# A fused attention kernel whose LayerNorm rows are normalised on ScalarE instead of VectorE

## The diff under test

VectorE keeps the statistics of all 20 LayerNorms. Of the 20 normalisations, 13 go to ScalarE: norms 1 and 2 of the four blocks of layer 0, and norm 0 of blocks 2, 4, 5, 6 and 7. ScalarE computes scale times x plus shift, two instructions of 128x128 for each norm, and GpSimd works out the shift, with two more small instructions (`neg_mean` and `shift`) of 128x2 for each. Seven norms stay on VectorE. The steps of the chain are moved: norm 1 and norm 2 come 1 to 2 steps later, and in block 4 and the blocks of the third list norm 0 and the query projection of layer 1 come half a step to 2 steps later; the statistics for norm 0 of layer 1 stay at step 11, or go from 11.5 to 12.5. One semaphore for finished norms becomes two, one for each engine.

```diff
--- before.py
+++ after.py
@@ -43,8 +43,9 @@
 
 
 CHAIN = {
-    0: (1, 1.5, 3, 4, 5, 6, 8, 9, 11, 12, 13, 14),
-    1: (1, 2, 4, 5.5, 6, 7.5, 8, 9.5, 11.5, 13, 15, 16.5),
+    0: (1, 1.5, 3, 4, 5, 7.5, 8, 10.5, 11, 12, 13, 14),
+    4: (1, 1.5, 3, 4, 5, 7.5, 8, 10.5, 11, 13.5, 14, 15),
+    1: (1, 2, 4, 5.5, 6, 8.5, 9, 11.5, 12.5, 15, 15.5, 17),
     3: (1, 1.5, 3, 4, 5, 6) + 6 * (0,),
 }
 
...
+
+
+def by_act(k, t):
+
+    layer, _b = BLOCKS[k]
+    return k >= 2 and k != AT_BLOCK[(1, 0)] if t == 0 else layer == 0
...
@@ -99,7 +106,7 @@
         add(s + 1, "proj_k", k, 0)
         add(s + 1, "split_k", k, 0)
         if layer == 0:
-            add(s + (2 if k > 1 else 0.5), "norm", k, 0)
+            add(s + (2.5 if k > 1 else 0.5), "norm", k, 0)
         add(s + 2, "proj_k", k, 1)
         add(s + 2, "split_k", k, 1)
         if layer == 0:
...
         e = PER_BLOCK * (k + 1)
-        steps = CHAIN[3 if layer else 0 if k in (0, 4) else 1]
+        steps = CHAIN[3 if layer else k if k in (0, 4) else 1]
         (out0, out1, heads, proj, stats1, norm1, stats2, norm2, stats_q, norm_q, x_q, proj_q) = [e + n for n in steps]
         add(out0, "out_t", k, 0)
...
+NORMED = {}
+STATS = [task[1:] for task in ORDER if task[0] == "stats"]
+for _kind, _k, _t in [task for task in ORDER if task[0] == "norm"]:
+    NORMED[_k, _t] = sum(by_act(*q) == by_act(_k, _t) for q in NORMED)
...
         var_eps = [sb(f"var_eps{i}", [128, QT]) for i in range(NM)]
+        neg_mean = [sb(f"neg_mean{i}", [128, QT]) for i in range(NM)]
+        shift = [sb(f"shift{i}", [128, QT]) for i in range(NM)]
         rstd = [sb(f"rstd{i}", [128, QT]) for i in range(NM)]
...
         k_split, q_split = sem("k_split"), sem("q_split")
-        stats_done, rstd_done, norm_done = sem("stats_done"), sem("rstd_done"), sem("norm_done")
+        stats_done, rstd_done = sem("stats_done"), sem("rstd_done")
+        normed_by = [sem("normed_by_dve"), sem("normed_by_act")]
...
+
+        def wait_normed(eng, k, t):
+
+            eng.wait_ge(normed_by[by_act(k, t)], NORMED[k, t] + 1)
...
                     elif kind == "stats":
                         pool.wait_ge(stats_done, NTH[task] + 1)
                         link(nc.gpsimd.tensor_scalar(var_eps[NTH[task] % NM][:, :], moments[NTH[task] % NM][:, :, 1], EPS, None, ALU.add))
-                        nc.gpsimd.tensor_tensor(rstd[NTH[task] % NM][:, :], var_eps[NTH[task] % NM][:, :], neghalf[:, :], ALU.pow).then_inc(rstd_done, 1)
+                        m = NTH[task] % NM
+                        if by_act(k, t):
+                            nc.gpsimd.tensor_scalar(neg_mean[m][:, :], moments[m][:, :, 0], -1.0, None, ALU.mult).then_inc(g_step, 1)
+                            chain[0] += 1
+                            link(nc.gpsimd.tensor_tensor(rstd[m][:, :], var_eps[m][:, :], neghalf[:, :], ALU.pow))
+                            nc.gpsimd.tensor_tensor(shift[m][:, :], neg_mean[m][:, :], rstd[m][:, :], ALU.mult).then_inc(rstd_done, 1)
+                        else:
+                            nc.gpsimd.tensor_tensor(rstd[m][:, :], var_eps[m][:, :], neghalf[:, :], ALU.pow).then_inc(rstd_done, 1)
                     elif kind == "norm" and t == 2:
                         layer, b = BLOCKS[k]
-                        pool.wait_ge(norm_done, NTH[task] + 1)
+                        wait_normed(pool, k, 2)
...
                         layer, b = BLOCKS[k]
                         if NTH[task] == 0:
                             pool.wait_ge(small_in, 48)
-                        pool.wait_ge(norm_done, NTH[("norm", k, 0)] + 1)
+                        wait_normed(pool, k, 0)
                         if layer == 1:
...
+                    elif kind == "norm" and by_act(k, t):
+                        layer, b = BLOCKS[k]
+                        dst, m = norm_target(k, t), NTH["stats", k, t] % NM
+                        src = z if (layer == 0 and t == 2) else res[:, b, :, :]
+                        act.wait_ge(rstd_done, NTH["stats", k, t] + 1)
+                        if t == 0:
+                            old = [q for q in JOB if q[0] == "x_t" and BLOCKS[q[1]][0] == layer and NTH[q] < NTH[("x_t", k, 0)]]
+                            if old:
+                                act.wait_ge(filled, JOB[old[-1]] + 1)
+                        if layer == 0 and t == 1 and b:
+                            act.wait_ge(ffn0_added, b)
+                        for i in range(QT):
+                            ins = nc.scalar.activation(dst[:, i, :], src[:, i, :], ACT.Identity, bias=shift[m][:, i:i + 1], scale=rstd[m][:, i:i + 1])
+                        ins.then_inc(normed_by[1], 1)
...
                         layer, b = BLOCKS[k]
                         src = z if (layer == 0 and t == 2) else res[:, b, :, :]
                         if layer == 0 and t == 2:
-                            dve.wait_ge(norm_done, NTH[("norm", k, 1)] + 1)
+                            wait_normed(dve, k, 1)
                         else:
                             res_writers(dve, k, t)
                         m = NTH[task] % NM
                         if NTH[task] >= NM:
-                            dve.wait_ge(norm_done, NTH[task] - NM + 1)
+                            wait_normed(dve, *STATS[NTH[task] - NM])
                         for i in range(QT):
                             ins = nc.vector.bn_stats(bn[m][:, i, :], src[:, i, :])
                         link(ins)
                         for i in range(QT):
                             ins = nc.vector.bn_aggr(moments[m][:, i, :], bn[m][:, i, :])
                         ins.then_inc(stats_done, 1)
-                    elif kind == "norm":
+                    elif kind == "norm" and not by_act(k, t):
                         layer, b = BLOCKS[k]
-                        dst, m = norm_target(k, t), NTH[task] % NM
+                        dst, m = norm_target(k, t), NTH["stats", k, t] % NM
                         src = z if (layer == 0 and t == 2) else res[:, b, :, :]
-                        dve.wait_ge(rstd_done, NTH[task] + 1)
+                        dve.wait_ge(rstd_done, NTH["stats", k, t] + 1)
                         if t == 0:
...
                         if layer == 0 and t == 1 and b:
                             dve.wait_ge(ffn0_added, b)
                         for i in range(QT):
                             ins = nc.vector.tensor_scalar(dst[:, i, :], src[:, i, :], moments[m][:, i, 0:1], rstd[m][:, i:i + 1],
                                                           ALU.subtract, ALU.mult)
-                        ins.then_inc(norm_done, 1)
+                        ins.then_inc(normed_by[0], 1)
...
                     elif kind == "max_x":
-                        dve.wait_ge(norm_done, NTH[("norm", k, 1)] + 1)
+                        wait_normed(dve, k, 1)
...
                 elif kind == "x_t":
                     layer, b = BLOCKS[k]
-                    pe.wait_ge(norm_done, NTH[("norm", k, 0)] + 1)
+                    wait_normed(pe, k, 0)
```

More of the change, by code:

```diff
@@ L740, in _ @@
                         ins.then_inc(stats_done, 1)
-                    elif kind == "norm":
+                    elif kind == "norm" and not by_act(k, t):
                         layer, b = BLOCKS[k]
-                        dst, m = norm_target(k, t), NTH[task] % NM
+                        dst, m = norm_target(k, t), NTH["stats", k, t] % NM
                         src = z if (layer == 0 and t == 2) else res[:, b, :, :]
-                        dve.wait_ge(rstd_done, NTH[task] + 1)
+                        dve.wait_ge(rstd_done, NTH["stats", k, t] + 1)
                         if t == 0:
-                            before = [q for q in JOB if q[0] == "x_t" and BLOCKS[q[1]][0] == layer and NTH[q] < NTH[("x_t", k, 0)]]
-                            if before:
-                                dve.wait_ge(filled, JOB[before[-1]] + 1)
+                            old = [q for q in JOB if q[0] == "x_t" and BLOCKS[q[1]][0] == layer and NTH[q] < NTH[("x_t", k, 0)]]
+                            if old:
+                                dve.wait_ge(filled, JOB[old[-1]] + 1)
                         if layer == 0 and t == 1 and b:
```

## What the kernel has to compute

```python
def _layernorm(x, axis=-1, eps=1e-05):
    m = jnp.mean(x, axis=axis, keepdims=True)
    v = jnp.var(x, axis=axis, keepdims=True)
    return (x - m) / jnp.sqrt(v + eps)
...
    # end of _L0_ffn_ref: yn is what layer 0 adds to x
    mu = jnp.mean(y, axis=-1, keepdims=True)
    var = jnp.var(y, axis=-1, keepdims=True)
    yn = (y - mu) * jax.lax.rsqrt(var + 1e-05) * ln_g + ln_b
...
    x = x + _L0_xattn_ref(ctx_1024, ctx_1024, _layernorm(x, axis=-1), ...)
    x = x + _L0_ffn_ref(_layernorm(x, axis=-1), ...)
    x = x + _L1_xattn_ref(_layernorm(x, axis=-1), ctx_1024, ctx_1024, mask_1x1xSxS2_ik0, ...)
    x = x + _L1_ffn_ref(_layernorm(x, axis=-1), ...)
```

## Where the time went without the edit

| what | value |
|---|---|
| time, median of 3 runs | 322.39 us (322.09 to 325.82) |
| profiled execution, its own time | 321.15 us |
| its span in the trace | 319.2 us |
| granted TensorE clock, mean | 0.957 |
| PE matmul busy | 268.7 us (84%) |
| VectorE busy | 254.3 us (80%) |
| ScalarE busy | 216.5 us (68%) |
| GpSimd busy | 101.6 us (32%) |
| waits of ScalarE's exponential for `st` from TensorE | 45.8 us in 102 waits |
| chain that ended last | PE 55%, DVE 15%, DMA 8%, ACT 7%, issue 7%, POOL 5% |

### One profiled run, no edit

How to read it: one execution, slowest core, us unless ns; L and a number is a source line. 1 busy time by engine, 2 the same in 40 slices (tenths; PEclk the granted TensorE clock), 3 DMA queues, 4 the chain that set the end, 5 groups by cost and what they waited for, 6 DMA issues and landing times.

```text
span 319.2 us, 14654 instructions
## 1 busy us (share of the span) xinstructions
PE 268.7 (84%) x6218; PEld 181.2 (57%) x6218; DVE 254.3 (80%) x685; ACT 216.5 (68%) x457; POOL 101.6 (32%) x218
## 2 busy tenths in 40 slices
PE   3219899989987999999999989989999998876522
PEld 1103376666755666767676656777677655643311
DVE  5208989988987998888999989987798996474772
ACT  3003179878885887777788878887667868793543
POOL 6836917303740772254235001643010001000100
PEclk9999789999999999999999999999999999999655
DMA  4614894820352065136024500252200000000000
GB/s 135 165 54 142 185 293 131 156 66 5 114 115 80 6 176 128 55 98 151 10 57 149 105 5 4 103 102 58 67 5 4 4 4 3 21 3 2 0 16 18
DMA packets 20374, 23.90 MB, mean 75 GB/s; under 512 B 2358, under 2 KB 17622, under 8 KB 19542
## 3 DMA queue, kind: packets, MB, share of 16 engines
q1 hardware_dynamic: 19484, 22.25, 27.1%
q10 hardware_dynamic: 826, 0.72, 0.9%
HBM read 13.38 MB, written 9.37 MB: 71 GB/s over the span
## 4 chain that ended last, share of the span: by engine, by line
PE 55%; DVE 15%; DMA 8%; ACT 7%; issue 7%; POOL 5%; ACTq 1%; SPq 1%; DVEq 0%; POOLq 0%
PE st L891 18%; PE pv L945 13%; PE sm L891 11%; PE side L891 9%; DVE masked L718 3%; DMA qst<-q_scratch 3%; ACT probs L590 3%; DMA q_scratch<-q_parts 2%; DVE row_max L715 2%; DMA qst<-max_rows 2%; PE side L1031 2%; ACT o_raw L597 1%; ACTq L367 1%; DVE bn L736 1%; DVE y L853 1%
## 5 line engine op out<-in xcount | busy, mean ns | idle before, releaser
L590 ACT ACTIVATE probs<-st 128x512 f32<-128x512 f32 x256 | 149.3, 596 | 48.0 <-PE st L891 45.8
L891 PE MATMUL sm<-kst,qst 128*32 128x512 bf16 x1024 | 111.5, 394 | 16.3 <-DMA qst<-q_scratch 13.9
L891 PE MATMUL st<-qst,kst 128*32 128x256 bf16 x2048 | 110.7, 275 | 0.1
L715 DVE TENSOR_REDUCE row_max<-sm 128x1 f32<-128x512 f32 x128 | 82.2, 682 | 21.3 <-PE sm L891 20.2
L718 DVE CUSTOM_DVE_ANT_0 masked<-sm,mask_max 128x512 bf16<-128x512 f32 x128 | 84.4, 685 | 12.0 <-PE sm L891 10.2
L891 PEld LDWEIGHTS st<-qst,kst 128*32 128x32 bf16 x2048 | 68.1, 97 | 33.2 <-ACT probs L590 2.3
L945 PE MATMUL pv<-probs,vst 128*32 128x256 f32 x1024 | 82.6, 385 | 3.1 <-ACT o_raw L597 2.3
L891 PE MATMUL st<-mask_exp,id 128*32 128x512 bf16 x512 | 54.5, 380 | 3.0 <-ACT probs L590 2.1
L891 PEld LDWEIGHTS sm<-kst,qst 128*32 128x32 bf16 x1024 | 35.9, 98 | 25.2 <-DMA qst<-q_scratch 14.6
L945 PEld LDWEIGHTS pv<-probs,vst 128*32 128x32 f32 x1024 | 33.0, 110 | 16.1 <-ACT o_raw L597 8.4
L555 POOL CAST max_parts<-row_max 128x8 bf16<-128x8 f32 x32 | 6.9, 215 | 87.4 <-DVE row_max L718 65.8
(11 more groups left out here) (121 smaller groups left out, 331.3 us busy)
## 6 DMA issues: line engine op xcount, KB each, us to landing
kst<-k_scratch SPq DMA_DIRECT2D x14, 384.0 KB, 5.9
k_scratch<-k_parts SPq DMA_DIRECT2D x7, 384.0 KB, 2.6
qst<-q_scratch SPq DMA_DIRECT2D x14, 192.0 KB, 5.5
k_scratch<-k_parts SPq DMA_DIRECT2D x7, 256.0 KB, 2.9
q_scratch<-q_parts SPq DMA_DIRECT2D x7, 192.0 KB, 2.7
k_scratch<-k_parts SPq DMA_DIRECT2D x10, 128.0 KB, 2.8
q_scratch<-q_parts SPq DMA_DIRECT2D x7, 128.0 KB, 3.2
ctx_sb<-ctxT SPq DMA_DIRECT2D x2, 256.0 KB, 2.8
```

The costliest lines, as they stand in the source:

```text
L590: nc.scalar.activation(probs[step % NP][:, 2 * odd:2 * odd + 2, :], st[half % NST][:, :, :], ACT.Exp, scale=SCALES[layer]).then_inc(exp_do ...
L715: nc.vector.tensor_reduce(m_out, sm[count % NSM][:, :], X, ALU.max).then_inc(max_taken, 1)
L891: ins = nc.tensor.matmul(out[c:c + 32], lhsT[:, c:c + 32], rhs, start=start, stop=stop)
```

## Expected

The prediction took TensorE as the bound, with VectorE beside it at layer 0's LayerNorms. It set 2 to 4 us won against 2 to 5 us lost, no change beyond a microsecond or so: 322.0 us, range 317.5 to 326.5 us.

## On the chip

Change in run time: +2.4%.

The changed kernel takes 329.67 us, the median of 4 runs (328.78 to 330.97), against 322.51 us for the kernel before (322.09 to 325.82). The ratio is 1.0243 with a 95% interval of 1.0195 to 1.0292: 7 to 8 us slower, outside the range that was given. That it is slower is clear; the interval begins just under 1.02, so that it is slower by over 2% is likely and no more. The ratios of this study come from the single fast runs and not from the medians, and the two can differ by a few tenths of a per cent (here the medians give 1.0222).

The account below looks back on a forecast made before the run.

Parts of the forecast that it names:

- what bounds the kernel: TensorE in most stretches, TensorE and VectorE together at layer 0's LayerNorms; at most about 5 us to win there.
- losses of 2 to 5 us: Summed loss set against 2 to 4 us won: ScalarE's added work holding TensorE, and VectorE waiting for GpSimd.
- the bursts: 13 bursts of 1 us between ScalarE's exponentials, each holding TensorE perhaps 0.2 us, 2 to 3 us lost in all.
- The gain: 26 instructions, 10.8 us, leave VectorE; most was hidden under TensorE, 2 to 4 us counted on the path.
- The wait behind norm 2: VectorE's statistics wait for GpSimd's three operations (2.4 us): perhaps 1 us in each of four chains, partly covered.
- The slower case: VectorE stands the whole 2.4 us in four chains, sm buffers run dry, TensorE stops: 331 us; slower by over 2%, chance 0.07.

## Afterwards

### Why the prediction was wrong

The prediction gave 322.0 us, no change, as a small gain from unloading VectorE against a small loss. The change made the kernel 2.43% slower (interval 1.95% to 2.92%), about 7.8 us of 321.

**The main cause.** The 13 norms were put on ScalarE, the engine that TensorE waits for between its two `st` buffers, and norm 2 was put at a step where VectorE then stands for what follows it. Both parts were measured.

- The kernel before with 13 idle pairs of ScalarE instructions, on which nothing depends, took 324.11 us against 321.00 (ratio 1.0101, 1.0062 to 1.0140) with the pairs at the norms' old places, and 323.71 us against 321.02 (1.0117, 1.0091 to 1.0144) with the pairs where the change has its norms: 2.7 to 3.8 us. In the second of these TensorE's waits for exponentials are those of the changed kernel (its matmuls 4.2 us against 2.1 before, its weight loads 11.5 against 6.2).
- The changed kernel with norm 2 one step earlier, in which VectorE's waits for GpSimd's add fall from 4.6 us to 0.6 us, took 326.78 us against 321.00 and has the ratio 1.0179 in place of 1.0243, about 2 us; the two intervals overlap, so this size is likely and not certain.
- The changed kernel with 11 of the 13 norms on ScalarE cut to one instruction of one column, so that a burst takes 0.38 us instead of 0.87 us, took 326.11 us against 320.98 (1.0157). With norm 2 one step earlier as well it took 324.61 us against 321.02 (1.0083, 1.0043 to 1.0122; 1.0112 by the medians).

**Half right: what bounds the kernel.** TensorE and VectorE together were said to be the limit around the LayerNorms of layer 0. For the same work there (50.30 us before, 54.91 us after) VectorE's busy time fell from 45.62 to 42.20 us, TensorE's rose a little (46.89 to 47.58), and TensorE's idle time grew from 3.4 to 7.3 us: TensorE stayed the busiest engine, and what grew was its waiting. That VectorE's load was worth little is shown by the run that took it away and put nothing on ScalarE, told further below.

**The step that failed: losses of 2 to 5 us.** The prediction added up 2 to 3 us for the bursts and up to 2 us for a partly covered wait of VectorE, and set this against 2 to 4 us won. Measured were 2.7 to 3.8 us for the bursts and about 2 us for the wait, at or just above the top of that sum; but the whole loss, the 7.8 us and the 1.3 us or so that were won against it, is some 9 us. With the measured sizes in its sum (3.5 to 4.6 us slower in all) the prediction would have said about 326 to 327 us, at the upper end of its own range. The 3 to 4 us beyond that stood in no term, and these runs do not isolate them.

**The gain: 10.8 us off VectorE, 2 to 4 us of it on the path, most likely too much.** The sum of the instructions' durations overstates what they occupy, as neighbours overlap: VectorE's busy time fell by 6.8 us. With 11 of the 13 norms cut down to one column on VectorE and nothing else changed, the kernel took 320.23 us against 320.98 (ratio 0.9972, 0.9937 to 1.0007, or 0.9 us) for 4.7 us less busy. The whole relief is worth about 1.3 us by that proportion; the interval allows anything from nothing to 2.9 us, so the prediction's lower end is not excluded. VectorE's norms into `z` stood for 3.1 us on the chain that ended last before, between 75 and 115 us, but a piece on that chain is not a gain of its length: the next engine may be nearly as late.

**The bursts: right in mechanism and nearly in size.** The prediction had 13 us of new work in bursts of 1 us, 0.2 us lost by each, 2 to 3 us. Measured were 0.48 us for one instruction, 0.87 us for a pair, and 2.7 to 3.8 us lost, 0.21 to 0.29 us for each burst.

The Trainium skill, page "Perfetto Trace Analysis", section "Optimizing Scalar/DVE Operations", says that if VectorE is saturated, offloading some work to ScalarE may make sense. Here VectorE was at 80%, not saturated, and ScalarE at 68%, and it did not pay: much of ScalarE's idle time is its exponentials' waiting for TensorE (45.8 us), and TensorE in turn waits for them, so work between them is not free.

**The wait behind norm 2: named, and taken as small.** The prediction took 1 us in each of four chains, partly covered. VectorE stood three times for 4.6 us in all, up to 2.3 us at once, and taking most of that away gave about 2 us back. The chain in the changed kernel's block 0 (start, us, what) shows it link by link; before, the same statistics began as soon as VectorE had worked off its reductions, at 86.68 us, just after GpSimd's add:

```profile
87.40 0.07 ACT z L687
87.48 0.31 issue
87.79 0.49 ACT z L687
88.28 0.07 issue
88.35 0.73 POOL z L593
89.08 0.07 issue
89.15 0.73 POOL z L594
89.89 0.07 issue
89.95 0.74 POOL res L595
90.69 0.02 issue
90.72 0.50 DVE bn L776 x2
```

From the start of ScalarE's norm 2 at 87.40 us to the statistics at 90.72 us are 3.3 us, of which 2.3 us were idle time of VectorE. TensorE's timeline shows both costs behind one another, in the brackets: first the exponential that came late behind norm 2, then the `sm` buffer that VectorE had not freed.

```profile
89.06 0.40 PE L931 MATMUL st<-qst,kst 128*32 128x256 bf16 x8 [0.58 <-ACT probs L616]
...
92.11 0.40 PE L931 MATMUL sm<-kst,qst 128*32 128x512 bf16 x4 [1.36 <-DVE row_max L755]
```

The steps by themselves are poor: with all norms on VectorE at the new steps the kernel took 333.53 us against 321.00, ratio 1.0368. That is more than the changed kernel loses, so the new steps suit norms on ScalarE better than norms on VectorE. Nor would the old steps have saved the change: with the norms on ScalarE at the old steps it took 327.75 us against 321.00 (1.0216), VectorE's wait gone but ScalarE standing 4.5 us for GpSimd's shift. If small work on GpSimd lies between two steps, the engine that makes the second step has to have other work for that time, or it stands.

**The slower case was given 7%.** It was worked out as 331 us, with VectorE standing for the full 2.4 us four times, 3 us won and 3 us for the bursts (its terms add up to 9.6 us, which from 322.4 us is 332). The measured 329.67 us is near it, and not for that reason: VectorE stood for 4.6 us and not 9.6 us, the relief was most likely smaller than 3 us, and the bursts cost about the 3 us assumed. Of the 7.8 us, 3.5 to 4.6 are measured or estimated from measured runs (2.7 to 3.8 for the bursts, 2.1 for the wait, less 1.3 for the relief). The other 3 to 4 us are not isolated. The trace has longer waits of TensorE that neither idle bursts nor the earlier norm 2 account for: 2.5 us in all for `xq` (1.6 of them from ScalarE) where it was 1.5 us before; that this makes up part of the rest was not tested.

### What to carry to other kernels

Before moving work to the engine with the lower busy share, look at who waits for it and with how many buffers: idle instructions put on that engine, in the kernel before, measure the cost of the move without the move (here 1.0101 to 1.0117). Leaving most of the work out on the old engine measures its gain (here 0.9972); the two together would have told the result's sign. When a step in an in-order queue is moved next to its consumer, count the small operations between them on every engine: moving the step the other way only hands the wait to another queue.

### What the runs showed of the hardware that was not expected

- A scaled and shifted ScalarE instruction takes 377 ns for one column, 482 ns for 128 and 592 ns for 256: leaving out 127 of 128 columns saves about a fifth. A VectorE `tensor_scalar` takes 263 ns for one column and 343 ns for 128.
- VectorE's norms from `res` took 555 ns on average and the same form from `z` 340 ns. With 11 norms cut to one column, the two whole instructions from `res` that were left, in block 0, took 612 ns. In block 0 of the kernel before, the slow pair (1.15 us at 78.25 us) ran while GpSimd worked on 128x256 tiles (78.17 to 81.92 us). What runs beside the norms was not varied, so the reason stays open.
- Between the first and the second time that ScalarE copies `pv` (47 to 57 us) the changed kernel lost 1.16 us. In this stretch the first moved norm runs, at 52.35 us, and TensorE has a gap of 0.78 us at 53.34 us that ends with no releaser the profile shows. Yet the kernel with all norms on VectorE at the new steps lost 1.12 us in the same place, the one with idle bursts at the new steps 1.06 us, and the one with idle bursts at the old steps 0.51 us, while the kernel that only cut VectorE's norms lost nothing. What does this, these runs did not single out.
